# One joint queue step for the score products of two attention stages, in a new order, and another form of a floor

## The diff under test

The diff makes one TensorE step (letter J) of what were a self step and a cross step: its loops run over two row groups of self and two of cross, with alternating products, and it waits for both stages. It has new strings for all four engines. The floor of the squared norms is taken with a `tensor_reduce` (maximum) over two lanes, the second of which holds 1e-24, instead of a `tensor_scalar`. The pairs of row groups are as before: (0, 1) and (2, 3) for self, (2, 3) and (0, 1) for cross.

```diff
 ORDER_TENSOR = (
-    "ONOAAONABSPPBABPZSZBCSAAZCSDSCZSCBBSCSECSDDSSDCSDEEMCCECME")
+    "AONOAANOPPBASBPZCZCBAABJDZJZJBJBJEJDSSDCCSSDSSDCEEMEME")
 ORDER_VECTOR = (
-    "NNNONOAAAAAPBBBPSSABSBOSCCCDDCCDDCCBDSSSEDESESESSSSESESSDMPSMMCPCSMCCESC")
+    "NNNONAAOOAAPAAPBBBCCCBBSSCCDDSCSCDDBDPDEEESSSSECCESSSSESSSDSMCMMSCMSCESP")
 ORDER_SCALAR = (
-    "KOAANBSAPBASZZBBCAAZSYCSSDZDSSBBDCDECEDDCEEDCCEEEM")
+    "KAOANAPBASBCZSZCBAAYBZDZDSCBBSSCCDDSSCCEDDEEEDEEEM")
 ORDER_GPSIMD = (
-    "NNSBASAAAABABBBBDDCEEMPMSCO")
+    "SNNBAAOASAAABBBBPBDCDEEMMCS")
 
 def shape_constants():
 
...
             n = f"local{l}"
             s.x = sb(f"{n}_x", [128, 128])
             s.xT = sb(f"{n}_xT", [128, 128])
-            s.ss = sb(f"{n}_ss", [128, 2 * LH])
+            s.ss = sb(f"{n}_ss", [128, 2 * LH, 2])
             s.sc = sb(f"{n}_sc", [128, 2 * LH])
             s.rn = sb(f"{n}_rn", [128, 2 * LH])
             s.rq = s.rn[:, LH:2 * LH].rearrange("p (c a) -> p a c", a=2)
...
                                         s[l][32 * (1 - a):32 * (1 - a) + 32].partition_broadcast(128)))
         LOADED = 16 * len(SETUP)
         LOCAL_LOADED = 16 * len(SETUP_LOCAL)
-        PREP_V_FIXED = 6
-        PREP_V_LOCAL = 12
-        PREP_V_BIAS = 20
+        PREP_V_FIXED = 8
+        PREP_V_LOCAL = 14
+        PREP_V_BIAS = 22
         N_PREP_P = 5
 
-        def stages(eng, order, prepare_local, self_stage, cross_stage, attention_head, attention_tail, mlp_head, mlp_tail, self_values=None, gelu_table=None, exp_table=None):
+        def stages(eng, order, prepare_local, self_stage, cross_stage, attention_head, attention_tail, mlp_head, mlp_tail, joint_scores=None, self_values=None, gelu_table=None, exp_table=None):
 
             def iteration(i):
                 parts = {}
...
                         parts["Z"] = self_values(at(i, SKEW["S"]))
                 if at(i, SKEW["C"]) is not None:
                     parts["C"] = cross_stage(at(i, SKEW["C"]))
+                if joint_scores is not None and (at(i, SKEW["S"]) is not None or at(i, SKEW["C"]) is not None):
+                    parts["J"] = joint_scores(at(i, SKEW["S"]), at(i, SKEW["C"]))
                 for l in range(2):
                     for letter, part in zip(LETTERS[l], (attention_head, attention_tail, mlp_head, mlp_tail)):
                         v = at(i, SKEW[letter])
...
                                          start=False, stop=True, skip_group_check=True)
                     last.then_inc(s.scores_n_psum, 8)
 
-            def head_scores(s, pair):
+            def head_scores(groups, w, n):
 
                 for j in range(GH):
-                    for g in pair:
+                    for s, g in groups:
                         rows = slice(32 * g, 32 * g + 32)
                         last = nc.tensor.matmul(scores_bank(s, g)[:, 128 * j:128 * j + 128], s.qmb[rows, j, :], s.kb[rows, :],
                                                 start=(j == 0), stop=(j == GH - 1 and not s.windowed), skip_group_check=True)
                         if j == GH - 1 and not s.windowed:
                             last.then_inc(s.scores_n_psum, 4)
-                if s.windowed:
-                    mask_band(s, pair, s.scores_n_psum)
-
-            def turned_scores(s, pair):
-
-                for g in pair:
+                if w is not None:
+                    mask_band(CROSS, CROSS.pairs[n], CROSS.scores_n_psum)
+
+            def turned_scores(groups, w, n):
+
+                for s, g in groups:
                     rows = slice(32 * g, 32 * g + 32)
                     nc.tensor.matmul(scores_bank(s, g), s.kT[rows, :], s.qm[rows, :, :], start=True, stop=False,
                                      skip_group_check=True)
                 for j in range(GH):
-                    for g in pair:
+                    for s, g in groups:
                         rows = slice(32 * g, 32 * g + 32)
                         last = nc.tensor.matmul(scores_bank(s, g)[:, 128 * j:128 * j + 128], hot_b[rows, j, :], s.negT[rows, :],
                                                 start=False, stop=(j == GH - 1 and not s.windowed), skip_group_check=True)
                         if j == GH - 1 and not s.windowed:
                             last.then_inc(s.scores_t_psum, 4)
-                if s.windowed:
-                    mask_band(s, pair, s.scores_t_psum)
-
-            def core16(s, v):
-
-                if not again(v):
+                if w is not None:
+                    mask_band(CROSS, CROSS.pairs[n], CROSS.scores_t_psum)
+
+            def joint_scores(v, w):
+
+                both = [s for s, u in ((SELF, v), (CROSS, w)) if u is not None]
+                pairs = [[(s, g) for s in both for g in s.pairs[n]] for n in range(2)]
+                if v is not None and not again(v):
                     pe.wait_ge(made_first, 2)
-                    if s.windowed:
+                if w is not None:
+                    if not again(w):
                         pe.wait_ge(prep_p, N_PREP_P)
-                pe.wait_ge(s.k_ready, v + STEP)
-                pe.wait_ge(s.low, v + STEP)
-                pe.wait_ge(s.q_wide, v + STEP)
-                head_scores(s, s.pairs[0])
-                yield
-                pe.wait_ge(s.max_done, v + 8)
-                head_scores(s, s.pairs[1])
-                yield
-                pe.wait_ge(s.max_done, v + STEP)
-                nc.tensor.transpose(s.even.bitcast(BF16)[:, 0:128], s.neg[:, :], ident_b[:, :]).then_inc(s.neg_psum, STEP)
-                yield
-                pe.wait_ge(s.neg_ready, v + STEP)
-                turned_scores(s, s.pairs[0])
-                yield
-                pe.wait_ge(s.exp_done, v + 8)
-                turned_scores(s, s.pairs[1])
+                    pe.wait_ge(CROSS.k_ready, w + STEP)
+                    pe.wait_ge(CROSS.low, w + STEP)
+                    pe.wait_ge(CROSS.q_wide, w + STEP)
+                if v is not None:
+                    pe.wait_ge(SELF.k_ready, v + STEP)
+                    pe.wait_ge(SELF.low, v + STEP)
+                    pe.wait_ge(SELF.q_wide, v + STEP)
+                head_scores(pairs[0], w, 0)
+                yield
+                if w is not None:
+                    pe.wait_ge(CROSS.max_done, w + 8)
+                if v is not None:
+                    pe.wait_ge(SELF.max_done, v + 8)
+                head_scores(pairs[1], w, 1)
+                yield
+                if v is not None:
+                    pe.wait_ge(SELF.max_done, v + STEP)
+                    nc.tensor.transpose(SELF.even.bitcast(BF16)[:, 0:128], SELF.neg[:, :], ident_b[:, :])\
+                        .then_inc(SELF.neg_psum, STEP)
+                yield
+                if w is not None:
+                    pe.wait_ge(CROSS.max_done, w + STEP)
+                    nc.tensor.transpose(CROSS.even.bitcast(BF16)[:, 0:128], CROSS.neg[:, :], ident_b[:, :])\
+                        .then_inc(CROSS.neg_psum, STEP)
+                yield
+                if w is not None:
+                    pe.wait_ge(CROSS.neg_ready, w + STEP)
+                if v is not None:
+                    pe.wait_ge(SELF.neg_ready, v + STEP)
+                turned_scores(pairs[0], w, 0)
+                yield
+                if w is not None:
+                    pe.wait_ge(CROSS.exp_done, w + 8)
+                if v is not None:
+                    pe.wait_ge(SELF.exp_done, v + 8)
+                turned_scores(pairs[1], w, 1)
                 yield
 
             def self_stage(v):
...
                     pe.wait_ge(LOC[0].resid, v - MLP_LAG)
                 nc.tensor.transpose(s.b0[:, 0:128], s.x[:, :], ident).then_inc(s.xT_psum, STEP)
                 yield
-
-                yield from core16(s, v)
 
                 for n, (h0, hn) in enumerate(SETS):
                     bank = s.b0 if n % 2 else s.b1
...
                 nc.tensor.matmul(s.b1[:, 0:128], wq_s[:, :], s.xT[:, 128:256], start=True, stop=True)
                 nc.tensor.matmul(s.b1[:, 128:256], s.xT[:, 0:128], wv_s[:, :], start=True, stop=True).then_inc(s.qv_psum, STEP)
                 yield
-                yield from core16(s, v)
-
                 pe.wait_ge(s.exp_done, v + STEP)
                 for j in range(GH):
                     for g in range(G):
...
                 last.then_inc(s.mlp_psum, STEP)
                 yield
 
-            stages(nc.tensor, ORDER_TENSOR, prepare_local, self_stage, cross_stage, attention_head, attention_tail, mlp_head, mlp_tail,
-                   self_values=self_values)
+            stages(nc.tensor, ORDER_TENSOR, prepare_local, self_stage, cross_stage, attention_head, attention_tail, mlp_head, mlp_tail, joint_scores, self_values)
 
 
 
...
             nc.vector.memset(CROSS.vm[:, :], 0.0).then_inc(prep_v, 1)
             for s in LOC:
                 nc.vector.memset(s.xT[64:128, 0:1], 0.0).then_inc(prep_v, 1)
+                nc.vector.memset(s.ss[:, :, 1:2], 1e-24).then_inc(prep_v, 1)
```

(5 more changed lines are left out.)

## The program it belongs to

```python
def self_attention(x, weight):            # 16 heads of 8, queries = keys = x
    y = x.reshape(b, t, 16, 8).transpose(0, 2, 1, 3)
    attn = softmax(einsum('bhtk,bhsk->bhts', y, y) / sqrt(8))
    o = einsum('bhts,bsc->bhtc', attn, x)             # every head weights the whole x
    return o.transpose(0, 2, 1, 3).reshape(b, t, 16 * c) @ weight

def cross_attention(query, key, value):   # 16 heads of 8, band |i - j| <= 64
    Q, K, V = (query @ Wq.T + bq), (key @ Wk.T + bk), (value @ Wv.T + bv)
    return softmax(where(band, Q K^T / sqrt(8), -inf)) V @ Wo.T + bo

def local_layer(x):                       # twice; 8 heads of 64, window 64
    q, k, v = split(shift_token(x) @ wqkv)
    q, k = l2norm(q) * q_scale, l2norm(k) * k_scale   # l2norm: t / clip(norm(t), 1e-12)
    x = x + softmax(window(rotary(q) * 8, rotary(k))) v @ wo
    a, g = split((layernorm(shift_token(x)) * lg + lb) @ w1 + b1)
    return x + (a * gelu(g)) @ w2 + b2

x = layernorm(x + self_attention(x, weight))
x = layernorm(x + cross_attention(x, ctx, ctx))
x = layernorm(x + local_layer(local_layer(x)))
```

## Where the time went without the edit

| | |
|---|---|
| Time, median of 3 runs | 1435.14 us (1433.28 to 1435.33) |
| The profiled execution | 1431.73 us, span 1429.9 us |
| TensorE busy (page) | 1319.3 us, 92% |
| VectorE, ScalarE, GpSimd busy | 77%, 69%, 53% |
| Stretch 600 to 1000 us: TensorE, VectorE, ScalarE, GpSimd busy | 384.83, 329.51, 292.49, 231.18 us; granted clock 1.00 |
| Sixteen small bf16 products of self (L537) and cross (L521) that met at 620.19 us | next step begins at 620.53 us |
| Cross attention's 32-column products (L636), four column strips at once | 1024 products, 34.6 us busy |
| Local exponentials (L855) | 495 ns mean each, and 243 ns for reading the accumulator |
| Local maxima (L1046) and their products (L1051); small local reciprocals (L1055), VectorE | 687 and 265 ns mean each; 169 ns |
| A local score step with its mask; a Z step (L609), TensorE | 615.11 to 616.54 us; 618.17 to 619.23 us |

### Profiler output for the unedited kernel

One profiled execution on the slowest core, in us unless ns is written; L12 is line 12 of the kernel. 1 busy time (PEld: TensorE's weight loads), 2 busy tenths in 40 slices (PEclk: granted clock), 3 DMA queues, 4 the chain that ended last, 5 costly groups with the idle time before them and its releaser, 6 DMA issues. The chain is left out here.

```text
span 1429.9 us, 39535 instructions
## 1 busy us (share of the span) xinstructions
PE 1319.3 (92%) x12472; PEld 920.6 (64%) x12472; DVE 1099.3 (77%) x3188; ACT 979.8 (69%) x2694; POOL 762.6 (53%) x843
## 2 busy tenths in 40 slices
PE   6789999999999999999999999999999999998964
PEld 3456666667666666666666766666676766666653
DVE  2668888888888888888888887888887888888542
ACT  2357777677777767777767777776777777776553
POOL 1136655655565565555555555566565565556442
PEclk7899999999999999999999999999999999999785
DMA  5000000000000000000000000000000000000000
GB/s 162 11 6 4 5 8 6 6 4 6 4 4 6 6 6 6 4 4 4 6 6 6 6 4 6 4 4 6 6 6 4 6 4 4 6 5 4 3 3 4
DMA packets 22219, 12.55 MB, mean 9 GB/s; under 512 B 5878, under 2 KB 21024, under 8 KB 22176
## 3 DMA queue, kind: packets, MB, share of 16 engines
q1 hardware_dynamic: 21600, 10.96, 2.7%
q10 hardware_dynamic: 576, 1.05, 0.2%
HBM read 9.91 MB, written 2.10 MB: 8 GB/s over the span
## 5 line engine op out<-in xcount | busy, mean ns | idle before, releaser
L1190 POOL TENSOR_TENSOR local_rn<-local_sc,half_neg 128x8 f32<-128x8 f32 x128 | 210.1, 1648 | 174.1 <-DVE local_sc L1038 100.6
L855 ACT ACTIVATE local_e<-local_ps,local_bias,local_rn 128x128 f32<-128x128 f32 x512 | 236.8, 495 | 40.7 <-DVE local_bias L1051 40.7
L1211 POOL TENSOR_TENSOR local_e<-local_e,local_rd 128x512 f32<-128x512 f32 x128 | 133.1, 1040 | 138.0 <-DVE local_rd L1055 138.0
L589 PE MATMUL self_ps<-self_z,self_e 128*128 128x129 f32 x1024 | 151.6, 289 | 5.7 <-ACT self_e L782 2.6
L609 PE MATMUL local_ps<-wz,self_kT 128*128 128x512 f32 x256 | 142.2, 638 | 1.8 <-ACT self_kT L788 1.0
L589 PEld LDWEIGHTS self_ps<-self_z,self_e 128*128 128x128 f32 x1024 | 130.1, 193 | 21.0 <-issue 11.6
L972 DVE SCALAR_TENSOR_TENSOR self_y<-self_ps,self_rd,self_y 128x128 f32<-128x128 f32 x448 | 133.3, 346 | 6.7
L805 ACT ACTIVATE self_z<-local_ps 128x512 f32<-128x512 f32 x128 | 76.9, 601 | 89.3 <-PE local_ps L609 89.3
L855 ACT ACTIVATION_READ_ACCUMULATOR local_e<-local_ps,local_bias,local_rn 128x1 f32 x512 | 124.2, 243 | 0.0
L1046 DVE TENSOR_REDUCE local_m<-local_ps 128x4 f32<-128x512 f32 x128 | 87.9, 687 | 42.9 <-PE local_ps L512 42.9
L835 ACT ACTIVATE local_sq<-local_ps 128x512 f32<-128x512 f32 x128 | 76.5, 597 | 46.1 <-PE local_ps L668 45.2
(11 more groups left out here) (171 smaller groups left out, 3404.4 us busy)
## 6 DMA issues: line engine op xcount, KB each, us to landing
self_xin<-x SPq DMA_DIRECT2D x32, 64.0 KB, 1.8
cross_cin<-ctx_in SPq DMA_DIRECT2D x32, 64.0 KB, 1.8
out<-local_out SPq DMA_DIRECT2D x32, 64.0 KB, 1.6
wqkv_s<-wqkv SPq DMA_DIRECT2D x2, 768.0 KB
wz<-w_heads ACTq DMA_DIRECT2D x4, 256.0 KB, 5.6
w_r<-w SPq DMA_DIRECT2D x2, 341.0 KB
con<-consts SPq DMA_DIRECT2D x1, 640.0 KB, 6.3
wo_s<-wo SPq DMA_DIRECT2D x2, 256.0 KB
```

Of the source, the lines that this page charges most:

```text
L589: last = nc.tensor.matmul(bank[:, 129 * j:129 * j + 129], s.e[:, h0 + j, :], s.z[:, h0 + j, :], start=True, stop=True)
L855: nc.scalar.activation(s.e[:, a, p, :], bank[:, 128 * p:128 * p + 128], ACT.Exp, bias=s.bias[:, a, p:p + 1], scale=s.rq[:, a, p:p + 1], ac ...
L1190: nc.gpsimd.tensor_tensor(s.rn[:, heads], s.sc[:, heads], half_neg[:, 0:LH], ALU.pow).then_inc(done, STEP)
L1211: nc.gpsimd.tensor_tensor(s.e[:, a, :, :], s.e[:, a, :, :], s.rd[:, a, :].unsqueeze(2).to_broadcast([128, LH // 2, 128]), ALU.mult)\
```

## Forecast, written ahead of the run

TensorE's queue, busy for 96% of the steady stretch, was taken to set the pace. Winning 3.4 us against some 3.1 us of partly absorbed waits, 0.6 us net over about 34 samples' worth, gave 1414 us, range 1368 to 1452 us.

## Measured

The edit hardly moved the run time (-0.44%).

The changed kernel takes 1429.11 us (median of 4 runs, 1426.85 to 1429.68) against 1435.14 us (1433.28 to 1435.33): a ratio of 0.9956, 95% interval 0.9941 to 0.9971. It is 6 us faster. The profiled execution of the changed kernel took 1429.33 us, with a span of 1427.5 us.

What follows compares the result with a forecast made beforehand.

Steps and rivals of the forecast that it cites:

- What TensorE saves: TensorE's score steps: two wide steps of 0.96 us and about 0.7 us of sixteen-product blocks go, 2.6 us a sample.
- the 0.81 us of idle time before the key product: TensorE's idle time before the key product: three MLP steps placed after the transpose of x should take it.
- The waits that come with it: Waits added at the joint steps and shifts: some 3.1 us a sample together, part of which should be absorbed.
- the last maximum of self: TensorE before the transpose after the second joint step: two local steps and three maxima on VectorE, 1.5 us idle.
- the exponentials of cross: Last joint step: it waits for four exponentials of 0.61 us behind 1.5 us of work, 0.8 us.
- the second joint step: After the first joint step VectorE owes four maxima while TensorE has 2.5 us of other work: 0.3 us idle.
- the shifts: ScalarE has its local exponentials ahead of the shifts: a wait of about 0.5 us.
- The net of the loop: Per sample, 3.4 us won against some 3.1 us of partly absorbed waits: 0.6 us net.
- The start: Whole run: 0.6 us per sample taken over about 34 samples' worth, 20 us, with no term for filling the pipeline.
- The floor: VectorE's floor, four times a sample: from 402 to 169 ns, 0.9 us a sample, which only loosens that queue.
- The way to the other side: Joint steps wait for the later stage, 4.5 us a sample, with a lower clock: about 1465 us; slower had 0.30.

## Afterwards

### Why the prediction was right on the side and wrong on the size

The prediction was 1414 us, 21 us faster, with a range of 1368 to 1452 us. The kernel took 1429.1 us against 1435.1 us: 6 us faster, so side and range held, and the size was three and a half times too large.

**The main cause.** Joining the score steps and reordering the queues took 80.6 us of busy time from TensorE (1319.3 to 1238.7 us), and this gave nothing by itself: with everything changed but the floor, TensorE was still busy for 69 us less (1249.9 us) and the kernel took 1434.2 us (ratio to before 1.0005, 0.9993 to 1.0016). In the loop 2.8 us of work a sample were taken from TensorE (39.92 to 37.14 us), but its idle time rose from 1.57 us a sample (41.49 us, busy for 384.83 of 400 us) to 3.92 us (41.06 us, busy for 361.87 of 400 us), so the period fell by 0.43 us only. The 11 us that this makes over 26 periods were paid again at the start, where sample 5 entered the pipeline at 206.1 instead of 188.4 us; with the start alone put back to the old order and separate steps the kernel took 1418.8 us. What was left is the end of the kernel, 9 us shorter than before. Nobody forecast that; it came with a granted clock of 1.00 where there had been 0.80 (1330 to 1360 us), whose cause is open, so part of the 6 us is luck.

Of what the whole change gained, the floor's part can't be told by adding: put into the old kernel alone it gave 1421.6 us, 12.3 us less, and taken out of the new kernel it cost 5 us. Seen from the old kernel with the new floor, the joint steps and the new order cost 7.5 us (1429.1 against 1421.6 us): they take only 0.07 us more from the period (41.13 to 41.06 us), and the start's loss is larger. With the old start they gain 2.8 us on it (1418.8 us).

**What TensorE saves: right.** It was forecast that four row groups take as long as two and that 2.6 us a sample go; 2.8 us went. The wide step takes 0.96 us for two and for four groups, sixteen small products take 0.34 us, and the 0.81 us of idle time before the key product went as forecast.

**The waits that come with it: right in kind and nearly in sum, wrong in place.** Forecast were 3.1 us at the joint steps. There they are 1.73 us: 1.20 us for the last maximum of self (1.5 forecast), 0.53 us for the exponentials of cross (0.8 forecast), and nothing at the second joint step or at the shifts. But 1.87 us more stand where none was forecast: 0.84 and 0.40 us for the MLP norm, where 0.34 us had stood before, and 0.63 us for a copy on ScalarE. The net of the loop, forecast at 0.6 us a sample, was 0.43 us. That what the joint steps wait for is on the path was shown by shortening it: with the maxima of self and cross over half of the keys the kernel took 1407.6 us and its period 40.42 us, with their exponentials over half of the queries 1399.5 us and 40.22 us.

The Trainium skill says in TensorEngine Tiling (Array Packing), Performance Considerations, PSUM Bottleneck, that packing the array speeds up TensorE but not the engines that empty PSUM, which may then become the limit. By that rule, the trace agrees: four groups finish in the 0.96 us of two, and VectorE then needs four maxima of 0.68 us and ScalarE four exponentials of 0.6 us before the same banks can be written again.

**The start: the step that failed.** The prediction multiplied 0.6 us a sample by 34 samples' worth, 20 us, and had no term for the iterations that fill the pipeline. Only 26 periods are regular, and at 0.43 us they gave 11 us. The start cost 17.7 us, the end gave 9.2 us, and the profiled executions differ by 2.4 us instead of 20. In the start a joint step has little else around it to fill its waits. Before, self's score products began at 36.80 us, while cross was still being prepared (its own began at 43.09 us); after, both wait for the later one, TensorE sat idle for 2.62 us before the first joint step with cross in it (42.63 us), and its granted clock was 0.64 from 40 to 50 us and 0.50 (the level of 1.2 GHz) from 50 to 60 us, where it had been 1.00 (2.4 GHz). The wide step took 1.87 us there (49.76 to 51.63 us) instead of 0.96 us. With the old start the clock over the first 80 us was 0.89 instead of 0.68, and sample 5 came in 14.5 us sooner.

**The floor: duration right, worth wrong.** It was forecast to fall from 402 to 169 ns (170 ns measured) and to count for little, since a TensorE that is busy for 96% of the time was taken to set the pace. In the old kernel it was worth 12.3 us, so this step failed as well. The mean of 402 ns hid a median of 224 ns and one floor a sample of almost 1 us, held up by a GpSimd product; this delay reached TensorE through VectorE's queue, and removing it took 0.36 us from the period, 0.27 us of it in waits of TensorE that the trace shows. In the new order the old floor has a median of 173 ns, and the period is 41.06 us with either form.

**The way to the other side.** The strongest way to a slower kernel was put at 4.5 us of waits a sample with a lower clock. In the loop the waits named above are 3.60 us a sample, and the granted clock is 1.00, so it did not come there; the start had both, waits and the lower clock. When the wide products of self and cross in a joint step ran one after the other, the kernel took 1468.8 us, with 1.67 us more of TensorE's work in a regular period that grew by 0.94 us, and a granted clock of 0.83 in one stretch of the loop. TensorE did not idle more there than elsewhere (busy for 18.75 and 18.54 of 20 us), and what made the clock fall was not tried. Nor was it tried to tell the joint steps from the new order, in the loop or at the start: no kernel had one without the other.

### What to carry to other kernels

When work is taken off an engine that is busy for 96% of the time, look at how long the other engines need between two of its steps: if their queues are full there, most of the gain turns into waits (here 2.35 of 2.8 us). Price the fill and the drain of a software pipeline on their own, since a step that waits for two stages costs most where nothing else can run, and a late TensorE there may also run at the lower clock. And look at the spread of a small instruction, not at its mean: one slow instance per period, which ended together with another engine's product, was worth 12 us in the old order, more than the large reordering.

### What the runs showed of the hardware

A VectorE `tensor_scalar` of 128x8 elements, all in SBUF, took 0.98 us instead of 0.17 us when it began while GpSimd ran a product of 1.04 us, and ended with it (605.63 and 605.61 us). The `tensor_reduce` in its place never took over 172 ns in 128 instances, also where the same GpSimd product was under way, as in the changed kernel:

```profile
618.68 0.17 DVE L1060 TENSOR_REDUCE local_sc<-local_ss 128x8 f32<-128x16 f32 x1
```

```profile
617.95 1.04 POOL L1177 TENSOR_TENSOR self_qm<-self_kT,con 128x512 f32<-128x512 f32 x1 [0.18 <-ACT self_kT L808]
```

A `tensor_tensor` of 128x4 elements with both inputs in SBUF took 0.46 us in the changed kernel (0.16 us at 631.01 us, by itself) and ended at 627.93 us, with GpSimd's product at 627.91 us:

```profile
627.47 0.46 DVE L1073 TENSOR_TENSOR local_bias<-local_m,local_rn 128x4 f32<-128x4 f32 x1
```

```profile
626.87 1.04 POOL L1224 TENSOR_TENSOR local_cosp<-local_cosp,local_rn 128x512 f32<-128x512 f32 x1
```

The Trainium skill says in SBUF — State Buffer, Who interferes with whom, that VectorE and GpSimd share a pair of ports that one of them holds for a whole instruction, that `tensor_scalar` and a `tensor_tensor` with two SBUF inputs can be blocked by it, and that `tensor_reduce` is not on this chip. By that rule, the traces agree in all three, with the numbers above.

The end of the kernel was not the same length in kernels that differ little: 153.7 us in the changed kernel and 160.7 us with the old floor in it, where the granted clock from 1330 to 1360 us was 1.00 and 0.78. What decides the clock there stays open.
